# Other places for the attention and norm steps between the feed-forward pieces of the last layer

**Profiler page.** One profiled execution on the slowest core, in us unless ns is written; L12 is line 12 of the kernel. 1 busy time (PEld: TensorE's weight loads), 2 busy tenths in 40 slices (PEclk: granted clock), 3 DMA queues, 4 the chain that ended last, 5 costly groups with the idle time before them and its releaser, 6 DMA issues. The chain is left out here.

```text
span 3357.7 us, 49365 instructions
## 1 busy us (share of the span) xinstructions
PE 2875.2 (86%) x20152; PEld 2057.6 (61%) x20152; DVE 2014.4 (60%) x2444; ACT 1408.3 (42%) x2065; POOL 1341.3 (40%) x947
## 2 busy tenths in 40 slices
PE   4899999968999999978887886788888888888888
PEld 3566666657777777745554554465666666666666
DVE  5666777633455545368888887455555555555553
ACT  1233333324444444444555552444444444444443
POOL 1355455524443333322222223544444444444442
PEclk8899999979999999989999897799999999999999
DMA  5000000010000000010001000000000000000000
GB/s 199 10 0 0 0 0 0 0 47 1 1 0 0 0 0 0 1 58 23 23 23 34 23 23 26 1 7 7 7 7 7 7 7 11 10 7 7 7 7 13
DMA packets 17026, 50.98 MB, mean 15 GB/s; under 512 B 1489, under 2 KB 7505, under 8 KB 16593
## 3 DMA queue, kind: packets, MB, share of 16 engines
q1 hardware_dynamic: 16848, 48.45, 4.1%
HBM read 40.05 MB, written 8.39 MB: 14 GB/s over the span
## 5 line engine op out<-in xcount | busy, mean ns | idle before, releaser
L551 POOL TENSOR_TENSOR l_h_low<-l_h,l_h_high 128x512 fp32r<-128x512 f32 x256 | 374.9, 1472 | 342.5 <-ACT l_h_high L546 342.4
L1755 POOL TENSOR_TENSOR l_h_low<-l_h,l_h_high 128x512 fp32r<-128x512 f32 x128 | 178.3, 1393 | 434.1 <-ACT l_h_high L1699 434.1
L544 ACT ACTIVATE l_h<-l_psh,bias_columns 128x512 f32<-128x512 f32 x256 | 175.7, 686 | 324.2 <-PE l_psh L466 323.4
L1325 POOL TENSOR_TENSOR l_scores<-l_scores,l_sums 128x640 f32<-128x640 f32 x64 | 85.8, 1341 | 452.1 <-DVE l_sums L1416 452.1
L466 PE MATMUL l_psag<-l_m_high,l_fc_high 128*128 128x512 f32 x512 | 241.7, 472 | 0.5 <-DVE l_m_low L505 0.5
L466 PE MATMUL l_pso<-l_h_high,l_w_high 128*128 128x512 f32 x512 | 228.7, 447 | 0.0
L466 PE MATMUL l_psh<-l_m_high,l_w_high 128*128 128x512 f32 x512 | 210.2, 411 | 14.5 <-issue 8.1
L466 PE MATMUL l_psag<-l_m_high,l_fc_low 128*128 128x512 f32 x512 | 210.3, 411 | 0.0
L466 PE MATMUL l_pso<-l_h_low,l_w_high 128*128 128x512 f32 x512 | 203.5, 397 | 0.0
L466 PE MATMUL l_psh<-l_m_high,l_w_low 128*128 128x512 f32 x512 | 203.5, 397 | 0.0
L466 PE MATMUL l_pso<-l_h_high,l_w_low 128*128 128x512 f32 x512 | 203.1, 397 | 0.0
(11 more groups left out here) (317 smaller groups left out, 7301.9 us busy)
## 6 DMA issues: line engine op xcount, KB each, us to landing
l_adj<-in_adj SPq DMA_DIRECT2D x16, 880.0 KB, 4.6
x_all<-in_x SPq DMA_DIRECT2D x16, 512.0 KB, 3.6
out_x<-x_all SPq DMA_DIRECT2D x16, 512.0 KB, 2.6
weights_a<-in_L_cond_W SPq DMA_DIRECT2D x2, 1024.0 KB, 16.5
l_w<-in_L_cond_mlp_w SPq DMA_DIRECT2D x2, 1024.0 KB, 6.3
weights_a<-in_L_cond_w_fc SPq DMA_DIRECT2D x1, 2048.0 KB, 7.4
x_all<-in_L_cond_Wm SPq DMA_DIRECT2D x1, 1536.0 KB, 7.3
x_all<-in_L_cond_film_w SPq DMA_DIRECT2D x2, 512.0 KB, 9.2
```

Source lines behind the costliest of these rows:

```text
L544: self.nc.scalar.activation(self.h[:, b], self.ps_h[:, j % 2], self.func, bias=self.b1[:, j:j + 1]).then_inc(self.act.sem, 1)
L551: self.nc.gpsimd.tensor_tensor(self.h_low[:, b], self.h[:, b], self.h_high[:, b], ALU.subtract).then_inc(self.low.sem, 1)
L1325: nc.gpsimd.tensor_tensor(a, a, r, ALU.mult).then_inc(g_pn.sem, 1)
L1755: nc.gpsimd.tensor_tensor(hidden_low[:, j % 2], hidden[:, j % 2], hidden_high[:, j % 2], ALU.subtract).then_inc(f_low.sem, 1)
```

**Starting point.**

| what | value |
|---|---|
| median of 3 runs | 3355.94 us (3353.7 to 3363.01) |
| profiled execution, its own time | 3359.46 us |
| span of the trace | 3357.7 us |
| TensorE matmul busy | 2875.2 us, 86% |
| VectorE busy | 2014.4 us, 60% |
| ScalarE busy | 1408.3 us, 42% |
| GpSimd busy | 1341.3 us, 40% |
| mean granted TensorE clock | 0.935 |

**Task.**

```python
def _rmsnorm(x, g):
    return x * jax.lax.rsqrt(jnp.mean(x * x, axis=-1, keepdims=True) + EPS) * g
...
h = _rmsnorm(x, g1) * (1.0 + scale1[:, None, :]) + shift1[:, None, :]
x = x + _mha(h, w_qkv, b_qkv, w_ao, b_ao, n_head)      # rope on q and k, softmax, 16 heads of 16
h = _rmsnorm(x, g2) * (1.0 + scale2[:, None, :]) + shift2[:, None, :]
a, gate = jnp.split(h @ w_fc + b_fc, 2, axis=-1)
x = x + (a * gate * sigmoid(gate)) @ w_fo + b_fo
```

**Patch.** The form of the tables changes for three layers; for layers 0 and 1 the new tables name the same steps, at the same pieces and in the same order for each engine, and are left out here. For the last layer many steps stand behind another piece than before, on all four engines. A number is the piece (3 x hidden tile + part) behind which the steps stand.

```diff
@@ three_stage
-def three_stage(engine, who, table, steps, part, parts, end=None, unrolled=False):
-    after = [[name for name, at in table if at.get(who) == g] for g in range(parts)]
-    early = {name for name, at in table if at.get("ahead") == 2}
+def three_stage(engine, who, order, steps, part, parts, end=None, unrolled=False):
+    after = [order[who].get(g, "").split() for g in range(parts)]
+    early = set(order["early"].split())
...
@@ schedule of the last layer
-L3_TABLE = [
-    ("perm0", dict(pe=1, pool=1, dve=1)), ("qk2", dict(pe=1, act=1)),
-    ("perm1", dict(pe=2, pool=2, dve=2)), ("qk3", dict(pe=2, act=2)), ("perm2", dict(pe=3, pool=3, dve=3)), ("perm3", dict(pe=4, pool=4, dve=4)),
-    ("v", dict(pe=4, dve=5)), ("kb0", dict(pool=5, dve=4)), ("s0", dict(pe=6, dve=6)), ("kb1", dict(pool=6)),
-    ("exp0", dict(act=7)), ("kb2", dict(pool=8)), ("sum0", dict(dve=8, pool=8)), ("s1", dict(pe=8, dve=8)),
-    ("exp1", dict(act=9)), ("t0", dict(pe=10, act=10)), ("s2", dict(pe=10, dve=10)), ("kb3", dict(pool=10)), ("sum1", dict(dve=9, pool=10)), ("pv0", dict(pe=11, act=11)),
-    ("exp2", dict(act=11)), ("t1", dict(pe=12, act=12)), ("s3", dict(pe=12, dve=12)), ("sum2", dict(dve=12, pool=12)), ("pv1", dict(pe=13, act=13)),
-    ("norm1.square", dict(act=12)), ("norm1.sum", dict(pool=12)), ("exp3", dict(act=13)),
-    ("norm1.variance", dict(pe=14)), ("norm1.guard", dict(dve=14)), ("norm1.invert", dict(pool=14)), ("sum3", dict(dve=14, pool=14)),
-    ("t2", dict(pe=14, act=14)), ("pv2", dict(pe=15, act=15)), ("norm1.spread", dict(pe=15)),
-    ("t3", dict(pe=16, act=16)), ("norm1.apply", dict(dve=16)), ("pv3", dict(pe=17, act=17)), ("proj", dict(pe=18, dve=18)),
-    ("norm2.square", dict(act=18)), ("norm2.sum", dict(pool=18)), ("norm2.variance", dict(pe=21)), ("norm2.guard", dict(dve=20)),
-    ("norm2.invert", dict(pool=20)), ("norm2.spread", dict(pe=22)), ("norm2.apply", dict(dve=22)), ("m_high", dict(act=22)), ("m_low", dict(dve=22)),
-    ("qk0", dict(pe=23, act=23, ahead=2)), ("qk1", dict(pe=23, act=23, ahead=2)),
-]
+L3_ORDER = dict(
+    pe={0: "perm0 perm1", 1: "qk2", 3: "qk3 perm2", 4: "perm3 v", 6: "s0", 9: "s1", 10: "t0", 11: "pv0 s2", 14: "t1 s3 pv1 norm1.variance t2",
+        15: "pv2", 16: "norm1.spread t3", 17: "pv3", 18: "proj", 21: "norm2.variance", 22: "norm2.spread", 23: "qk0 qk1"},
+    act={0: "qk2", 3: "qk3", 7: "exp0", 8: "norm1.square", 9: "exp1 t0", 11: "pv0", 12: "exp2 t1", 13: "pv1 exp3", 14: "t2", 16: "pv2", 17: "t3 pv3",
+        19: "norm2.square", 23: "m_high qk0 qk1"},
+    pool={0: "perm0", 2: "perm1", 4: "perm2 perm3", 5: "kb0 kb1", 7: "kb2", 9: "sum0", 10: "kb3 sum1", 12: "norm1.sum sum2", 13: "norm1.invert",
+        14: "sum3", 18: "norm2.sum", 22: "norm2.invert"},
+    dve={0: "perm0", 1: "perm1", 2: "perm2 perm3", 4: "kb0", 5: "v", 6: "s0", 7: "sum0 s1", 11: "sum1 s2", 13: "sum2 s3", 14: "norm1.guard sum3",
+        18: "norm1.apply proj", 21: "norm2.guard", 22: "norm2.apply", 23: "m_low"},
+    early="qk0 qk1")
 def layer3(nc, mem, sg, T, K):
```

More of the change, by code:

```diff
@@ L633 @@
[L633 to L642, removed]
+L0_ORDER = dict(
+    pe={4: "c norm1.mean", 8: "norm1.variance norm2.mean", 10: "norm1.spread", 11: "norm2.variance", 14: "norm2.spread", 15: "b"},
+    act={4: "norm1.square", 8: "norm2.square", 14: "m_high"},
+    pool={4: "norm1.sum", 6: "norm1.invert", 8: "norm2.sum", 9: "norm2.invert", 15: "turn_in scan"},
+    dve={0: "norm1.sum", 2: "norm1.center", 4: "skip norm2.sum", 6: "norm1.guard", 8: "norm2.center norm1.apply", 10: "norm2.guard", 12: "norm2.apply",
+        13: "m_low", 15: "turn_in scan"},
+    early="b turn_in scan")
@@ new lines @@
+L1_ORDER = dict(
+    pe={0: "scores v", 5: "transposes", 7: "norm1.variance attend", 9: "proj norm1.spread", 12: "norm2.variance", 14: "norm2.spread", 15: "qk"},
+    act={0: "exp v", 3: "norm1.square", 5: "transposes", 9: "norm2.square", 12: "in_high", 14: "m_high", 15: "k"},
+    pool={3: "norm1.sum", 5: "norm1.invert", 9: "norm2.sum", 11: "norm2.invert"},
+    dve={0: "softmax_a", 1: "softmax_b", 5: "norm1.guard", 6: "attend", 8: "proj", 9: "norm1.apply", 11: "norm2.guard", 12: "in_low",
+        13: "norm2.apply", 14: "q m_low"},
+    early="in_high in_low q qk k")
@@ L729, in _ @@
             steps = {"b": b_products, "c": c_products, **n1.steps("pe", "norm1"), **n2.steps("pe", "norm2")}
-            three_stage(pe, "pe", L0_TABLE, steps, ff.part("pe", pe), 2 * HJ, ff.tensor_end(pe))
+            three_stage(pe, "pe", L0_ORDER, steps, ff.part("pe", pe), 2 * HJ, ff.tensor_end(pe))
         @block.scalar
@@ L735, in _ @@
             steps = {**n1.steps("act", "norm1"), **n2.steps("act", "norm2"), "m_high": split.scalar_high}
-            three_stage(act, "act", L0_TABLE, steps, ff.part("act", act), 2 * HJ)
+            three_stage(act, "act", L0_ORDER, steps, ff.part("act", act), 2 * HJ)
         @block.gpsimd
@@ L749, in _ @@
             steps = {"turn_in": turned_sum, "scan": sine_part, **n1.steps("pool", "norm1"), **n2.steps("pool", "norm2")}
-            three_stage(pool, "pool", L0_TABLE, steps, ff.part("pool", pool), 2 * HJ)
+            three_stage(pool, "pool", L0_ORDER, steps, ff.part("pool", pool), 2 * HJ)
         @block.vector
@@ L788, in _ @@
             steps = {"turn_in": turn_in, "scan": scan, "skip": skip, "m_low": split.vector_low, **n1.steps("dve", "norm1"), **n2.steps("dve", "norm2")}
-            three_stage(v, "dve", L0_TABLE, steps, lambda n, u, g: None, 2 * HJ, back)
+            three_stage(v, "dve", L0_ORDER, steps, lambda n, u, g: None, 2 * HJ, back)
             v.wait_ge(s_xo.sem, s_xo.after(NG - 1))
@@ L934, in _ @@
                      **n1.steps("pe", "norm1"), **n2.steps("pe", "norm2")}
-            three_stage(pe, "pe", L1_TABLE, steps, ff.part("pe", pe), 2 * HJ, ff.tensor_end(pe))
+            three_stage(pe, "pe", L1_ORDER, steps, ff.part("pe", pe), 2 * HJ, ff.tensor_end(pe))
         @block.scalar
@@ L979, in _ @@
                      "norm1.square": norm1_square, "norm2.square": norm2_square}
-            three_stage(act, "act", L1_TABLE, steps, ff.part("act", act), 2 * HJ)
+            three_stage(act, "act", L1_ORDER, steps, ff.part("act", act), 2 * HJ)
         @block.gpsimd
@@ L990, in _ @@
             steps = {**n1.steps("pool", "norm1"), **n2.steps("pool", "norm2"), "norm2.invert": norm2_invert}
-            three_stage(pool, "pool", L1_TABLE, steps, ff.part("pool", pool), 2 * HJ)
+            three_stage(pool, "pool", L1_ORDER, steps, ff.part("pool", pool), 2 * HJ)
         @block.vector
@@ L1048, in _ @@
                      **n1.steps("dve", "norm1"), **n2.steps("dve", "norm2")}
-            three_stage(v, "dve", L1_TABLE, steps, lambda n, u, g: None, 2 * HJ, back)
+            three_stage(v, "dve", L1_ORDER, steps, lambda n, u, g: None, 2 * HJ, back)
     sg.close_layer(NG)
@@ L1546, in step_of @@
                 return lambda engine, n, w: front_step(n, w, name)
-            names = [name for name, at in L3_TABLE if who in at and name[:2] not in ("no", "m_")]
+            names = [name for part in L3_ORDER[who].values() for name in part.split() if name[:2] not in ("no", "m_")]
             return {**{name: step_of(name) for name in names}, **norms}
@@ L1660, in _ @@
             norms = {**n1.steps("pe", "norm1"), **n2.steps("pe", "norm2"), "norm1.variance": norm1_variance}
-            three_stage(pe, "pe", L3_TABLE, by_name(front_step, "pe", norms),
+            three_stage(pe, "pe", L3_ORDER, by_name(front_step, "pe", norms),
                         lambda n, u, g: ff_part(n, u, g // 3, g % 3), 3 * HJ, lambda n, u: down(n, HJ - 1), unrolled=True)
@@ L1711, in _ @@
                      "m_high": split.scalar_high}
-            three_stage(act, "act", L3_TABLE, by_name(front_step, "act", norms),
+            three_stage(act, "act", L3_ORDER, by_name(front_step, "act", norms),
                         lambda n, u, g: ff_part(n, u, g // 3, g % 3), 3 * HJ, unrolled=True)
@@ L1757, in _ @@
             norms = {**n1.steps("pool", "norm1"), **n2.steps("pool", "norm2"), "norm1.sum": norm1_sum, "norm2.sum": norm2_sum}
-            three_stage(pool, "pool", L3_TABLE, by_name(front_step, "pool", norms),
+            three_stage(pool, "pool", L3_ORDER, by_name(front_step, "pool", norms),
                         lambda n, u, g: ff_part(n, u, g // 3, g % 3), 3 * HJ, unrolled=True)
@@ L1827, in back_end @@
                 last.then_inc(s_ffo.sem, 1)
-            three_stage(v, "dve", L3_TABLE, by_name(front_step, "dve", {**n1.steps("dve", "norm1"), **n2.steps("dve", "norm2"), "m_low": split.vector_low}),
+            three_stage(v, "dve", L3_ORDER, by_name(front_step, "dve", {**n1.steps("dve", "norm1"), **n2.steps("dve", "norm2"), "m_low": split.vector_low}),
                         lambda n, u, g: ff_part(n, u, g // 3, g % 3), 3 * HJ, back_end, unrolled=True)
```

**Outcome.** Faster: a run takes 3.5% less time than it did.

| kernel | median | runs | ratio to the kernel before, 95% interval |
|---|---|---|---|
| before | 3359.48 us | 4 (3353.7 to 3363.36) | |
| after | 3239.22 us | 4 (3238.48 to 3243.05) | 0.9646 (0.9627 to 0.9665) |

The change takes 120.3 us off, 3.5%.

The account below looks back on a forecast made before the run. TensorE was taken as the last layer's limit, its matmuls plus idle time; 5.9 us a group over about 13 groups, 77 us, less 5 us, came off, giving 3284 us, range 3252 to 3330.

Parts of the forecast that it names:

- the limit: In the last layer TensorE is the limit; the time is its matmuls plus what it stands idle, no product added or removed.
- the price of the clock: TensorE granted 0.73 for a stretch after the 3.6 us wait; whether a shorter wait spares that was not in the sum.
- all three waits: TensorE's waits per group of eight sequences: norm1 variance 3.6 us, last down product 2.6, second transposes 2.5; 8.7 in all.
- Its sum of waits: Last layer: 5.9 us a group over about 13 groups, 77 us, less 5 us for ends and waits that move.
- The variance: TensorE's norm1 variance, last layer: its 3.6 us wait keeps about 2.3 us, for VectorE's work on scores; 1.3 us gone.
- The second transposes: On TensorE, two feed-forward pieces later, so GpSimd's scaled scores should be ready: 2.5 us a group gone.
- The last down product: On TensorE, waits for nothing as its high part precedes m_high; next gate may wait 0.5 us for m_low: 2.1 us gone.
- The slower side: Five steps in a row needing ScalarE or VectorE answers: 9.5 us of waits a group, about 3367 us; chance of slower 0.05.

**Why the prediction was wrong: it sized the waits and left out the clock.**

The main cause of the measured 120.3 us: three steps of the helper engines stood at places that made TensorE wait 3.6, 2.6 and 2.5 us in every group of the last layer, and these waits also pulled TensorE's clock down to half, for 122.9 us in that layer. The change moves the three; the waits fall from 136.7 to 62.2 us (74.5 us), and the half-clock time to 23.9 us (50 us by half of the difference). With only three steps of the old order moved (third key blocks on GpSimd a piece earlier, GpSimd's sum of the norm1 squares ahead of scaling the third scores, ScalarE's m_high, the high part of the feed-forward's input, behind the last high part of the hidden tiles) the kernel took 3227.25 us, ratio 0.9598 to the kernel before, against 0.9646 for the whole change. So the other moved steps together give nothing; they cost some 0.5%.

The prediction was 3284 us, and its range of 3252 to 3330 did not hold the measured 3239.22. Step by step:

- It took TensorE for the limit, and the time for its matmuls plus what it stands idle. The limit is right, but the matmuls were taken as fixed. Their busy time in the last layer fell by 48.3 us (1066.9 to 1018.6 us) with the same work.
- It put the price of the clock at nothing. This is the step that failed. That TensorE was granted 0.73 behind the longest wait had been seen, and was left out of the sum. It is worth about 50 us: with unread products run in the three waits of the kernel before, everything else unchanged, the kernel took 3312.78 us against 3362.38, 49.6 us less, and the half-clock time fell to 6.8 us. Added to the 72 us of waits that the prediction did count, it gives 3356 - 72 - 50 = 3234 us, against 3239.22 measured.
- It let the change act on all three waits. Right: they went from 8.7 us a group to 2.3 us, with 1.4 us of new ones beside them (0.8 us for m_low, the low part of the feed-forward's input, and 0.5 us for the copied probabilities).
- Its sum of waits, 5.9 us a group over 13 groups less 5 us, was 72 us, and 74.5 us were measured. That it comes so near is in part luck: in the steady part it was 5.0 us a group and not 5.9, but 14 to 16 groups had these waits, and not 13.
- The variance was to keep about 2.3 us of its wait, for VectorE's sum, maximum and subtraction of scores. TensorE's own work of under 1.8 us is the fourth scores (1.09 us) and the second value products (0.65 us), by their lengths in the trace of the kernel before. The releaser was right (VectorE's subtraction) and the size near: 1.9 us.
- The second transposes were to find their scores ready, since they stand two pieces later: 2.5 us gone. The wait did go from 2.5 to 0.4 us, but it was never that of the second transposes, so the number is right by luck and the reason wrong. The list of waits names a line that makes all four transposes; the wait was that of the first, whose place did not change at all. The first waited because GpSimd built the third key blocks (2.05 us) ahead of scaling its scores. A filling of 2.15 us put ahead of the second transposes left the wait at 2.5 us and lengthened the path.
- The last down product was to wait for nothing, and the next gate 0.5 us for m_low. Right in kind: 44.3 us fell to 2.4 us; m_low costs more, 0.8 us in the steady part and 14.5 us over 15 groups. With m_high alone moved, behind the last high part, the kernel before gained 31.8 us (3364.09 to 3332.31 us).
- The slower side named five steps in a row that each need an answer of another engine. A small part of it did show: the fourth scores and their subtraction make the variance wait 1.9 us, 26.2 us in all, where with the three moves alone it waits 3.3 us. The waits sum to 13.6 us less there, and the kernel is 12 us faster.
- The range ended at 3252 us, 32 us below the forecast. A known term that is left out of the sum belongs in the range at least: one stretch of 3.4 us at half clock in each of 13 groups would have been 3.4 x 13 / 2 = 22 us, and the trace has two or so a group.

Half of the difference comes near what filling the three waits gave: 116.1 us less at half clock (122.9 to 6.8) would be 58 us by that estimate, and 49.6 us were measured. Of the 122.9 us 9.0 passed while TensorE stood idle, with no product to run slower; the busy part alone (113.8 to 6.8) gives 54 us. What makes the last 4 us was not measured.

**What to carry to other kernels.**

The waits of TensorE had two prices here, their own length and the slower clock behind many of them, and the second was hidden in the busy time: two fifths of the gain (50 of 120 us). So sum the half-clock time of the stage in the trace and put its price into the forecast of a change that takes the waits away; here that was about half of the time, as the 128x512 products started 0.43 us apart in place of 0.23. In a schedule of several engines find for each wait the one helper step that ran too early or too late, by the timeline of the helper and not only by the line of the waiter; three such moves did here what a rewritten order of the whole layer did. The same move had no fixed price: 32 us in one order, about 50 us in the other.

**What the runs showed of the hardware.**

- Work that nobody reads made the kernel faster. Four products of 128x512 in each wait of 3.6 us took 23.4 us off (3364.09 to 3340.67 us); all three waits filled took off 49.6 us (3362.38 to 3312.78 us).
- Short waits were enough. No wait of the steady part was longer than 3.6 us, and the clock fell about twice in each group: in one of them it fell to half 1 us after the end of a wait of 3.5 us, and the next 3.4 us ran at 0.51 although TensorE was then busy without a gap.
- Not every wait did it. In the kernel before, all 14 waits ahead of the norm1 variance (up to 3.6 us) had a stretch at half clock that began within 2 us of their end, 9 of the 16 for the first scores (2.5 us), and 6 of the 16 ahead of the last down product (2.6 us, in one of the six 6.0 us). In the changed kernel even waits of 1.9 us had one, 7 of 14; with ScalarE's m_high put back there, so that the 2.6 us wait returned, it was all 14.
- So what the clock did here wasn't a sum over waits. With the 2.6 us wait taken away and the 3.6 us and 2.5 us ones kept, the half-clock time fell only from 122.9 to 112.6 us; with the others mostly gone, the same wait made the difference between 23.9 and 78.5 us. How the waits combine was not settled.
